# The 1024-channel query convolution by minimal filtering, with its tap sums made on the chip

### What does this kernel compute?

```python
# x: (B, S, 512); LATENT = 1024, 16 heads of 64; KSZ = 3
q = _causal_conv1d(_causal_conv1d(q, qc1_w, qc1_b, N_HEADS), qc2_w, qc2_b, 1)   # the second: 1024 -> 1024, 3 taps
k = _causal_conv1d(_causal_conv1d(k, kc1_w, kc1_b, N_KV), kc2_w, kc2_b, 1)
q = q.reshape(B, S, N_HEADS, HEAD_DIM) + 0.5 * k_mean[:, :, None, :]
q = _l2norm(q)
...
xn = _layernorm(x, axis=-1)
s = _L1_attn_ref(xn, ...)
g = _silu(_L1_ffn_ref(xn, ...))
x = x + s * g
```

### Which lines change?

The three taps of the second query convolution are replaced by minimal filtering over pairs of tokens: two outputs from four products instead of six. Each input tile becomes four combinations of 256 columns (three differences on VectorE, one sum on GpSimd), which ScalarE and VectorE split into fp32r high and low parts. Of the four weight matrices, two are the outer taps and two are half of the sum of taps with either sign of the middle one (the half is taken on the output). GpSimd makes these sums for the first batch row, 48 additions of 128x512 in 16 jobs, in five places, and they are stored to DRAM for both rows. An output tile now reads eight weight tiles instead of six, with matmuls of 256 columns instead of 512, into three PSUM banks, and VectorE combines the parts in four operations. The first convolution does the keys first and takes ten weight tiles of three matrices instead of eight of four. The scaling of the last FFN's input is done tile by tile among the first query tiles. The core of the diff:

```diff
-N_QKV, N_C1, N_C2, N_KC2, N_WO = 12, 8, 48, 4, 8
+N_QKV, N_C1, N_C2, N_KC2, N_WO = 12, 10, 64, 4, 8
...
+def mix_load(sp, m, s, job):
+
+    if job >= 2:
+        sp.wait_ge(s.mixed_stored[job % 2], job // 2 * 32)
+    if job == MIX_EARLY:
+        sp.wait_ge(s.st_back, KX)
+    mt, kh = divmod(job, 2)
+    for tap in range(TAPS):
+        sp.dma_start(mix_buffer(m, job)[:, tap, :], m.A["wf"][WF_C2 + mt * 6 + tap * 2 + kh]).then_inc(s.taps_loaded[job % 2], 16)
+
+
+def mix_store(sp, m, s, job):
+
+    mt, kh = divmod(job, 2)
+    sp.wait_ge(s.mixed_ready, (job + 1) * TAPS)
+    sp.dma_start(m.mixed[mt * 4 + kh], mix_buffer(m, job)[:, 2, :]).then_inc(s.mixed_stored[job % 2], 16)
+    sp.dma_start(m.mixed[mt * 4 + 2 + kh], mix_buffer(m, job)[:, 1, :]).then_inc(s.mixed_stored[job % 2], 16)
+
+
+def mix_next(sp, m, s, job):
+
+    mix_store(sp, m, s, job)
+    if 1 <= job and job + 1 not in (MIX_EARLY, MIX_EARLY + 1, N_MIX):
+        mix_load(sp, m, s, job + 1)
+
+
+def mix(pool, m, s, job, part):
+
+    g = mix_buffer(m, job)
+    if part == 0:
+        pool.wait_ge(s.taps_loaded[job % 2], (job // 2 + 1) * TAPS * 16)
+        ins = pool.tensor_tensor(g[:, 0, :], g[:, 0, :], g[:, 2, :], ALU.add)
+    elif part == 1:
+        pool.wait_ge(s.mixed_ready, job * TAPS + 1)
+        ins = pool.tensor_tensor(g[:, 2, :], g[:, 0, :], g[:, 1, :], ALU.add)
+    else:
+        pool.wait_ge(s.mixed_ready, job * TAPS + 2)
+        ins = pool.tensor_tensor(g[:, 1, :], g[:, 0, :], g[:, 1, :], ALU.subtract)
+    ins.then_inc(s.mixed_ready, 1)
...
+MIX_IN_BC = {8: (0, 1), 12: (2,), 17: (3,), 21: (4,)}
+MIX_IN_FFN = {9: 5, 15: 6, 21: 7, 27: 8, 33: 9, 39: 10}
+MIX_IN_QKV = {1: 11, 3: 12, 5: 13, 7: 14, 9: 15}
+
+
+MIX_AT = {i: (job, part) for job, at in ((2, (0, 1, 2)), (3, (6, 7, 9)), (4, (13, 14, 15))) for part, i in enumerate(at)}
...
+def c2_source(m, k):
+
+    mt, r = divmod(k, C2_PER)
+    u, kh = divmod(r, 2)
+    if u < 2:
+        return m.A["wf"][WF_C2 + mt * 6 + (0, 2)[u] * 2 + kh]
+    return m.mixed[mt * 4 + (u - 2) * 2 + kh]
...
+def c2_banks(t):
+
+    return 2 * (t % 2), 2 * (t % 2) + 1, B_V + t % 2
...
-    def conv_q(o, f):
-
-
-        out = m.ps[:, B_CV + f, :]
-        first_n = A_C2 + C2_PER * f
-        for x in range(MQ * TAPS):
-            if x % 4 == 0:
-                tile_split(pe, s, o.at, first_n + x // 4)
-            hi, lo = w_part(m, first_n + x // 4, x % 4)
-            t, k = divmod(x, TAPS)
-            mm = split3(pe, out, hi, lo, padded(m.q1h, t, k), padded(m.q1l, t, k), x == 0, x == MQ * TAPS - 1)
-            if x % 4 == 3:
-                mm.then_inc(s.w_used, 1)
-            if x == 7:
-                norm(o.f + (f - 1), (f - 1) % 2)
+    def conv_q(t):
+
+
+        for x in range(C2_PER):
+            u, kh = divmod(x, 2)
+            n = A_C2 + C2_PER * t + x
+            out = m.ps[:, c2_banks(t)[max(u - 1, 0)], (VT if u == 1 else 0):(T if u == 1 else VT)]
+            tile_split(pe, s, at, n)
+            for k in range(4):
+                kt = 4 * kh + k
+                if t == 0 and u == 0:
+                    pe.wait_ge(s.v_lo, b * MQ + (kt + 1))
+                hi, lo = w_part(m, n, k)
+                mm = split3(pe, out, hi, lo, v_part(m, kt, u), v_part(m, kt, u, 1), kt == 0, kt == MQ - 1)
+            mm.then_inc(s.w_used, 1)
+            if x == 3:
+                norm(row + MK + t - 1, (t - 1) % 2)
...
+    def v_high(t):
+
+        act.wait_ge(s.v_dve, b * MQ + (t + 1))
+        act.wait_ge(s.v_pool, b * MQ + (t + 1))
+        if t == 2:
+            for i in range(2):
+                act.wait_ge(s.mixed_stored[i], N_MIX // 2 * 32)
+        act.activation(v_all(m, t, 0), v_full(m, t), ACT.Copy).then_inc(s.v_hi, 1)
+
+    for i in range(N_C1):
+        act.wait_ge(s.w_used, at.tiles + (A_C1 + i + 1 + RING))
+        t = i - MK
+        if t < 0:
+            act.activation(padded(m.k1h, i, PAD), m.ps[:, i % 4, :], ACT.Identity,
+                           bias=m.att_b[:, MQ + i:MQ + i + 1]).then_inc(s.c1_hi, 1)
+        else:
+            if t >= 2:
+                act.wait_ge(s.v_dve, b * MQ + (t - 1))
+                act.wait_ge(s.v_pool, b * MQ + (t - 1))
+            act.activation(m.q1[:, t % 2, PAD:PAD + T], m.ps[:, i % 4, :], ACT.Identity,
+                           bias=m.att_b[:, t:t + 1]).then_inc(s.q1_ready, 1)
+        make_hi(act, m, s, at, A_C1 + i + RING)
+        if i < 2:
+
+            act.wait_ge(s.mean_mm, b * 2 + (i + 1))
+            act.activation((m.nn, m.k_mean)[i][:, :], m.ps[:, (B_QMEAN, B_KMEAN)[i], :], ACT.Copy).then_inc(s.mean_copied, 1)
+        if t >= 2:
+            v_high(t - 2)
+    for t in range(MK):
...
-        for k in range(2):
-            make_hi(act, m, s, at, A_KC2 + 2 * t + k + RING)
+        if t:
+            for k in range(2):
+                make_hi(act, m, s, at, A_KC2 + 2 * t + k + RING)
         squares(row + t, t)
     norm(row)
-    for i in range(MQ // 2):
-        o = AttBody(act, b, i)
-        for f in range(2):
-            for k in range(C2_PER):
-                make_hi(act, m, s, o.at, A_C2 + C2_PER * f + k + RING)
-                if k == 2:
-                    norm(o.f + (f - 1))
-                    if i == 0 and f == 0:
-                        for kx in range(KX):
-                            high_part(act, m, s, b, 2, kx)
-            squares(o.f + f, f)
+    for t in range(MQ):
+        for k in range(C2_PER):
+            make_hi(act, m, s, at, A_C2 + C2_PER * t + k + RING)
+            if k == 3:
+                norm(row + MK + t - 1)
+                if 1 <= t <= KX:
+                    high_part(act, m, s, b, 2, t - 1)
+        squares(row + MK + t, t % 2)
...
+    def differences(t):
+
+        dve.wait_ge(s.q1_ready, b * MQ + (t + 1))
+        if t >= 4:
+            dve.wait_ge(s.v_lo, b * MQ + (t - 3))
+        even, odd = (m.q1[:, t % 2, k:k + T:2] for k in range(2))
+        next_even, next_odd = (m.q1[:, t % 2, k:k + T:2] for k in range(2, 4))
+        for u, x, y in ((0, even, next_even), (1, next_odd, odd), (3, next_even, odd)):
+            ins = dve.tensor_tensor(v_full(m, t, u), x, y, ALU.subtract)
+        ins.then_inc(s.v_dve, 1)
+
+    def v_low(t):
+
+        dve.wait_ge(s.v_hi, b * MQ + (t + 1))
+        dve.tensor_tensor(v_all(m, t, 1), v_full(m, t), v_all(m, t, 0).bitcast(F32), ALU.subtract
+                          ).then_inc(s.v_lo, 1)
+
+    for t in range(MQ + 3):
+        if t < MQ:
+            differences(t)
+        if t >= 3:
+            v_low(t - 3)
...
+    def scaled_input(k):
+        dve.tensor_tensor(m.xn[:, k, :], m.xn[:, k, :], m.rstd[:, :], ALU.mult).then_inc(s.ln_xn, 1)
+
+    def halves(t):
+        return m.qb[:, t % 2, :].rearrange("p (n two) -> p two n", two=2)
+
+    def outer_parts(t):
+
+        dve.wait_ge(s.w_used, at.tiles + (A_C2 + C2_PER * t + C2_PER // 2 + RING))
+        dve.wait_ge(s.qsq_ready, row + MK + t - 1)
+        dve.scalar_tensor_tensor(halves(t), m.ps[:, c2_banks(t)[0], :].rearrange("p (two n) -> p two n", two=2),
+                                 m.att_b[:, NF + MK + t:NF + MK + t + 1],
+                                 m.k_mean[:, :].rearrange("p (n two) -> p two n", two=2), ALU.add, ALU.add).then_inc(s.half_out, 1)
+
+    def inner_parts(t):
+
+        sums, differences = (m.ps[:, bank, 0:VT] for bank in c2_banks(t)[1:])
+        dve.wait_ge(s.w_used, at.tiles + (A_C2 + C2_PER * t + 6 + RING))
+        dve.wait_ge(s.half_out, (b * MQ + t) * 2 + 1)
+        dve.scalar_tensor_tensor(halves(t), sums.unsqueeze(1).to_broadcast([P, 2, VT]), 0.5, halves(t),
+                                 ALU.mult, ALU.add).then_inc(s.half_out, 1)
+        dve.wait_ge(s.w_used, at.tiles + (A_C2 + C2_PER * (t + 1) + RING))
+        dve.wait_ge(s.half_out, (b * MQ + t) * 2 + 2)
+        dve.scalar_tensor_tensor(m.qb[:, t % 2, 0:T:2], differences, 0.5, m.qb[:, t % 2, 0:T:2], ALU.mult, ALU.add)
+        dve.scalar_tensor_tensor(m.qb[:, t % 2, 1:T:2], differences, -0.5, m.qb[:, t % 2, 1:T:2], ALU.mult, ALU.add
+                                 ).then_inc(s.qb_ready, 1)
...
-    normalise(dve, m, s, b, 2)
+    outer_parts(0)
     final_k(row + 1, 1, 1)
+    inner_parts(0)
     for t in range(MQ):
-        with_mean(row + MK + t, t % 2, m.k_mean, MK + t, A_C2 + C2_PER * (t + 1) - 1)
+        if t + 1 < MQ:
+            outer_parts(t + 1)
+        if t < KX:
+            scaled_input(t)
         final_q(row + MK + t, t % 2, t)
+        if t < KX:
+            low_part(dve, m, s, b, 2, t)
+        if t + 1 < MQ:
+            inner_parts(t + 1)
...
+        if k in (4, 6, 8):
+            mix_all(pool, m, s, b, (11 + k // 2,))
+        t = k - N_QKV - MK - RING
+        if 0 <= t < MQ:
+
+            pool.wait_ge(s.q1_ready, b * MQ + (t + 1))
+            if t >= 4:
+                pool.wait_ge(s.v_lo, b * MQ + (t - 3))
+            pool.tensor_tensor(v_full(m, t, 2), m.q1[:, t % 2, 1:1 + T:2], m.q1[:, t % 2, 2:2 + T:2],
```

(144 more changed lines are left out.)

### What does the profiler show before the change?

The page is one execution under the profiler, slowest core; times in us unless marked ns, Lnnn a source line. Parts: engine busy times, 40 slices in busy tenths (PEclk is TensorE's granted clock), DMA queues, the critical chain, the costliest instruction groups (busy, mean ns, idle before and its releaser), DMA issues.

```text
span 2749.7 us, 42434 instructions
## 1 busy us (share of the span) xinstructions
PE 2641.3 (96%) x15334; PEld 2105.9 (77%) x15334; DVE 2015.4 (73%) x3060; ACT 1447.6 (53%) x2978; POOL 1407.6 (51%) x1020
## 2 busy tenths in 40 slices
PE   6999999999999899999989999999999998999998
PEld 4788888888887677767867888888888776787686
DVE  4899999999993443254788999999999835423547
ACT  5655555555555442274465555555555554323833
POOL 3566667666760144443355666666666502443532
PEclk9999999999999999999999999999999999999999
DMA  3444444444434332212524444444444343322043
GB/s 105 134 150 150 150 149 150 150 150 146 154 131 122 99 89 85 84 44 90 170 85 152 145 158 148 146 148 155 148 147 149 129 138 84 85 85 85 2 146 119
DMA packets 159182, 340.57 MB, mean 124 GB/s; under 512 B 19200, under 2 KB 20992, under 8 KB 158464
## 3 DMA queue, kind: packets, MB, share of 16 engines
q1 hardware_dynamic: 152064, 327.22, 37.0%
q10 hardware_dynamic: 6912, 10.64, 1.1%
HBM read 334.78 MB, written 3.01 MB: 123 GB/s over the span
## 4 chain that ended last, share of the span: by engine, by line
PE 81%; DVE 12%; ACT 4%; issue 2%; POOL 0%; DMA 0%; ACTq 0%; DVEq 0%
PE ps L337 14%; PE ps L339 14%; PE ps L338 14%; PE ps L1012 4%; PE ps L1034 4%; PE ps L1036 4%; PE ps L1035 4%; PE ps L1424 3%; PE ps L1425 3%; PE ps L1000 3%; PE ps L1017 3%; PE ps L988 2%; DVE ps L1212 2%; PE ps L1785 2%; DVE s_tok L1266 2%
## 5 line engine op out<-in xcount | busy, mean ns | idle before, releaser
L454 POOL TENSOR_TENSOR w_lo<-raw,w_hi 128x512 fp32r<-128x512 f32 x576 | 846.2, 1478 | 646.6 <-ACT w_hi L447 646.0
L447 ACT ACTIVATE w_hi<-raw 128x512 fp32r<-128x512 f32 (+1 forms) x688 | 430.4, 628 | 532.5 <-PE ps L339 278.5
L337 PE MATMUL ps<-xl,w_hi 128*128 128x512 f32 x1472 | 597.5, 406 | 17.6 <-DVE xl L531 6.6
L339 PE MATMUL ps<-xh,w_hi 128*128 128x512 f32 x1472 | 577.3, 392 | 0.0
L338 PE MATMUL ps<-xh,w_lo 128*128 128x512 f32 x1472 | 575.9, 391 | 0.0
L1212 DVE TENSOR_TENSOR_SCAN ps<-eL,ident 128x512 f32<-128x512 f32 x256 | 458.3, 1790 | 0.5
L1121 ACT ACTIVATE Xd<-Xk,to_end 128x64 f32<-128x64 f32 x768 | 222.1, 338 | 355.0 <-DVE Xk L1204 355.0
L1324 POOL TENSOR_TENSOR yacc<-yacc,ysq 128x512 f32<-128x512 f32 x112 | 144.7, 1292 | 433.0 <-ACT ysq L1140 433.0
L337 PEld LDWEIGHTS ps<-xl,w_hi 128*128 128x128 f32 x1472 | 278.1, 189 | 81.7 <-issue 10.7
L339 PEld LDWEIGHTS ps<-xh,w_hi 128*128 128x128 f32 x1472 | 277.6, 189 | 61.7
L338 PEld LDWEIGHTS ps<-xh,w_lo 128*128 128x128 f32 x1472 | 278.9, 189 | 56.2 <-issue 3.0
(11 more groups left out here) (236 smaller groups left out, 4784.6 us busy)
## 6 DMA issues: line engine op xcount, KB each, us to landing
raw<-in_wf SPq DMA_DIRECT2D x576, 256.0 KB, 4.1
eL<-step_decay SPq DMA_DIRECT2D x128, 512.0 KB, 4.1
eC<-chunk_decay SPq DMA_DIRECT2D x128, 384.0 KB, 4.5
raw<-in_wi SPq DMA_DIRECT2D x168, 256.0 KB, 2.6
q_scale<-in_q_scales SPq DMA_DIRECT2D x56, 256.0 KB, 3.5
xn<-in_x ACTq DMA_DIRECT2D x2, 1024.0 KB, 6.0
fx<-in_x ACTq DMA_DIRECT2D x2, 1024.0 KB, 4.8
out_x<-xo ACTq DMA_DIRECT2D x8, 256.0 KB, 2.4
```

The lines of the kernel that those rows point to most:

```text
L337: pe.matmul(out, hi, xlo, start=first, stop=False)
L339: return pe.matmul(out, hi, xhi, start=False, stop=last)
L447: act.activation(m.w_hi[:, n % RING, :], src, ACT.Copy).then_inc(s.hi_ready, 1)
L454: pool.tensor_tensor(m.w_lo[:, n % RING, :], src, m.w_hi[:, n % RING, :].bitcast(F32), ALU.subtract).then_inc(s.lo_ready, 1)
```

### How fast was the old version?

| | us |
|---|---|
| median of 3 runs | 2750.56 (2747.28 to 2751.52) |
| profiled execution | 2751.47, span 2749.7 |
| PE busy | 2641.3 (96%) |
| PEld busy | 2105.9 (77%) |
| VectorE (DVE) busy | 2015.4 (73%) |
| ScalarE (ACT) busy | 1447.6 (53%) |
| GpSimd (POOL) busy | 1407.6 (51%) |

### What did the forecast say?

TensorE was taken to set the pace in the second query convolution, with GpSimd a near second after the change. 90 - 8 - 8 - 3 - 4 gave about 67 us off: 2683 us, range 2660 to 2712 us.

### What happened to the run time?

The edit saved 0.59% of the run time.

The kernel after takes 2732.86 us in the median (2731.76 to 2736.23), against 2749.88 us for the kernel before beside it: a ratio of 0.9941, 95% interval 0.9924 to 0.9958, some 17 us faster. The forecast was 2683 us with 2660 as the lower and 2712 us as the upper end, so the direction was right and the gain a quarter of what was forecast.

What follows compares the result with a forecast made beforehand.

Steps and rivals of the forecast that it cites:

- the shorter query tiles: Second query convolution: 96 half-length matmuls 0.12 us apart, a tile 12.9 us, 5.6 us less; sixteen tiles give 90 us.
- the tight weight pipeline: Query tiles: GpSimd's subtractions 10.4 us, ScalarE's square ahead of the next rounding; about 0.5 us per tile back, 8 us.
- the input transform and the key norms behind it: Before the query tiles: transform costs about 4 us per batch row, VectorE's key norms 1 to 2 us; 8 and 3 summed.
- the tap sums: First batch row: 48 GpSimd additions of about 1.3 us fall mostly in idle time; 4 us for waits and transfers.
- this price of the waits: Tap sums: their waits and transfers together were counted at 4 us.
- The opposite case: Query tiles: 0.19 us weight loads space the short matmuls, a tile takes 19.6 us, total about 2785 us; chance of slower 0.05.

### Why the gain was a quarter of what was forecast

The forecast set 90 us off for the shorter query tiles and gave back 8 us for the tight weight pipeline, 11 us for the input transform and the key norms behind it, and 4 us for the tap sums: 67 us. By the traces and runs it was about 85, 29 and 36 us, which leaves 20 us; the medians say 17 us.

**The main cause: the tap sums cost 36 us, not 4.** With the sums left out the kernel took 2696.8 us against 2732.86 us with them. The forecast let the 48 additions fall mostly where GpSimd idles, at no price, and counted 4 us for their waits and transfers, for which it had no row. The step that failed is this price of the waits. With all additions in place, but without the stores, most of the loads and most of the waits on them, the kernel took 2704.8 us, and with all loads and stores, placed later in the order and without the additions, 2698.7 us: alone, the additions cost 8 and the transfers 2 us. The rest of the 36 us comes only where the two are coupled. SyncE issues all loads of weights in one order, and the change put the sums' waits into that order: for the scan's end before the first late taps (TensorE then stood 11.58 us in the FFN), for the stores before the scan, and for GpSimd's additions between the projection's tiles. There GpSimd's own order holds the same additions between the low parts of the same tiles, so that each waits for the other: low part, three additions, store and load of taps, load of weights of 4.21 us, rounding, low part. The chain shows three such turns between 971.7 and 1007.6 us, and in each turn SyncE issues the loads of no more than two new weight tiles. With all of the work kept and only these waits moved to later places in the two orders the kernel took 2713.9 us, so 19 of the 36 us are shown to be the order. The other 17 us are not taken apart by a run. If the additions' and the transfers' own 8 and 2 us add up, 7 us are left for waits; the chain of that kernel still has three waits of the same kind on it, before the scan, at the FFN's end and in the projection.

**The query tiles were right.** The forecast took a weight load to hide behind a half-length matmul, at 0.12 us for each, and 12.9 us for a tile with 0.5 us of slack lost. Matmuls of 256 columns start 0.12 us apart in the trace, and a tile takes 13.30 us, later 13.16, against 18.54 us: about 5.3 us in each of 16 tiles, 85 us where 82 were forecast. The opposite case, a load of 0.19 us as the distance of the matmuls, did not come. The Trainium skill, on the page "TensorE: Matmul & The Clock Gate", section "Back-to-back issue gap", says that the spacing in a stream is set by the load and the matmul together, overlapped; the trace agrees for 256 columns, where loads of 0.19 us keep up with matmuls 0.12 us apart, while the 131 ns that the page gives for 512 columns is not reached here (230 to 240 ns).

**The input transform and the key norms were mis-sized, 29 us instead of 11.** In the second batch row, which makes no sums, the attention from its norm to the last query tile went from 222.9 to 195.0 us, 28 us less, where eight tiles at 5.3 us give 42: about 14.5 us per row are lost. 10.5 us of it stand before the rotation of the first key tile, the rest between there and the first query tile. The forecast took ScalarE at 2.6 us per tile as the limit of the transform and VectorE's four operations as nearly as long. In the trace VectorE is the limit: its operations took 32.0 us for the eight tiles, 4.0 us a tile, and they are on the chain one after another from 2357.4 to 2389.5 us, while the forecast had 2.1 us a tile for TensorE. The first key tile's norm stands behind them on VectorE, and TensorE waits 5.0 us for it.

What makes them so long are the differences: 24 of them took 21.5 us, 0.96 us each in the mean, while the fastest took 0.41 us. Two runs tell why. With neighbouring columns in place of every second one they still took 0.96 us and the time was 2735.3 us, so it isn't the stride. With one operand read from PSUM they took 0.48 us and the time fell by 11.4 us to 2721.4 us: VectorE's operations with both operands in SBUF wait for GpSimd's, which was subtracting weights and adding columns all through this stage. The Trainium skill says on the page "SBUF — State Buffer", section "SBUF: two separate sides", that VectorE and GpSimd share a pair of ports as an exclusive lock; these runs agree with it. Of the 29 us this lock is shown for 11 only, as the subtractions of 1024 columns still have both operands in SBUF and became longer in that run.

The rest was not isolated. Part of it is the key tiles' norms, whose reciprocals of 3.36 us stand on the chain up to 2410 us with TensorE behind them. Another part, which the forecast did not have, is TensorE's clock: after the transform's waits the granted clock was 0.50, the lower level of 1.2 GHz, from 2390 to 2395 us and again from 2416 to 2422 us, where the kernel before shows 1.00 from 2373 to 2390 us and 0.93 from 2400 to 2422 us. As an estimate from these rows, half of the 10.1 us in which TensorE was busy at that level is lost, 5 us, against some 1.5 us before.

**Smaller steps.** The forecast gave back 0.5 us a tile because ScalarE's square of a tile stands ahead of the next rounding. A tile did take 0.4 us more than the 12.9 us without it (13.30 us), but not for that reason: TensorE was busy in all of the 70 us from 2430 to 2500 us, and the difference is the norm and rotation, which take it 0.79 and 0.96 us together with 11.5 us of matmuls, where the forecast had 1.4 us for them. So this number was met by luck. The norm of the FFN's input in four parts lies among query tiles that follow one another by 13.30 us, against 13.16 us after the last part; if it is the cause, it costs some 0.1 us a tile.

### What carries over to other kernels?

Side work for an idle engine has to be priced by the queues that it passes through and not by its own time: each of its loads and stores puts a wait into an order that other work depends on, and two such orders that hold each other's steps run in a circle. Look at what stands behind each new wait in the queue, and place the wait so late that it is met when the queue comes to it. Where VectorE and GpSimd work in the same stage, as in this transform, count VectorE's operations with two SBUF operands one after the other with GpSimd's, or give them an operand from PSUM.

### What was not expected of the hardware?

VectorE lost far more than GpSimd when they shut each other out: of the differences in both rows the fastest took 0.41 us and the slowest 1.52 us, and between 2335 and 2392 us the mean was 0.96 us; GpSimd's subtractions of weights went there only from 1.27 us at best to 1.42 us in the mean. With one operand in PSUM, GpSimd's sums of 256 columns got longer instead, 1.23 us in the mean against 0.82. TensorE's clock also fell after the 11.58 us of idle time in the FFN: busy time of the engines by stretch in the kernel after (stretch us, length, then busy us and count for PE, PEld, DVE, ACT and POOL, the granted clock, DMA share and GB/s).

```profile
872.20:875.70 3.50, 3.50 (x8) 2.79 (x9) 0.58 (x1) 0.00 (x0) 0.00 (x0) 0.50 0.97 373
876.60:880.00 3.40, 3.40 (x16) 2.79 (x15) 0.84 (x2) 1.96 (x5) 0.00 (x0) 1.00 0.47 102
```

Right after the wait the granted clock is 0.50, the lower level of 1.2 GHz, and from 876.6 us it is full again: 8 matmuls fit into 3.5 us where 16 fit into 3.4 us afterwards, so the wait took, as an estimate, nearly 2 us more than its own length.
